# A three-layer DiT with a rotation: the first layer's work in another order, with another instruction for one column

**Profile.** One profiled execution on the slowest core, in us unless ns is written; L12 is line 12 of the kernel. 1 busy time (PEld: TensorE's weight loads), 2 busy tenths in 40 slices (PEclk: granted clock), 3 DMA queues, 4 the chain that ended last, 5 costly groups with the idle time before them and its releaser, 6 DMA issues.

```text
span 550.1 us, 8504 instructions
## 1 busy us (share of the span) xinstructions
PE 394.2 (72%) x3201; PEld 261.3 (47%) x3201; DVE 358.1 (65%) x1134; ACT 128.2 (23%) x222; POOL 165.6 (30%) x167
## 2 busy tenths in 40 slices
PE   2599987336281875565799878567688947897697
PEld 1445756234160654454345764245334734355337
DVE  4643249999999798895546795887556163466411
ACT  1021122000000101111233002685221203573230
POOL 3100773552708354501101414601300212132202
PEclk9996667676776877976699759689999968699899
DMA  8942300000010100011000030000000000000001
GB/s 202 225 95 51 67 0 2 4 8 5 7 12 0 12 7 8 11 13 12 0 0 2 0 92 1 0 1 3 1 0 2 1 0 0 1 2 3 1 0 43
DMA packets 27112, 12.33 MB, mean 22 GB/s; under 512 B 22136, under 2 KB 25760, under 8 KB 26992
## 3 DMA queue, kind: packets, MB, share of 16 engines
q1 hardware_dynamic: 26428, 10.47, 9.4%
q10 hardware_dynamic: 644, 1.33, 1.0%
HBM read 10.09 MB, written 1.70 MB: 21 GB/s over the span
## 4 chain that ended last, share of the span: by engine, by line
PE 45%; DVE 41%; issue 5%; ACT 3%; DMA 2%; POOL 2%; SPq 0%; DVEq 0%; POOLq 0%; ACTq 0%
PE ps L280 10%; PE ps L281 8%; DVE fcol L723 8%; PE ps L672 6%; DVE fcol L738 5%; PE ps L293 4%; DVE kexp L999 3%; PE ps L439 3%; PE ps L358 3%; PE ps L532 3%; PE ps L561 2%; DVE xn L863 2%; DVE rowmax L966 2%; DVE Pm L726 1%; PE ps L369 1%
## 5 line engine op out<-in xcount | busy, mean ns | idle before, releaser
L1307 POOL TENSOR_TENSOR x<-x,delta 128x144 f32<-128x144 f32 x48 | 23.5, 492 | 123.0 <-DVE delta L1023 66.6
L293 PE MATMUL ps<-W,ident 64*64 64x66 f32 x128 | 17.7, 273 | 54.0 <-DVE W L741 53.6
L293 PEld LDWEIGHTS ps<-W,ident 64*64 64x64 f32 x128 | 12.7, 170 | 66.6 <-DVE W L741 60.2
L280 PE MATMUL ps<-xmT,w 128*128 128x512 f32 (+1 forms) x60 | 35.2, 670 | 8.3 <-DVE xmT L878 8.3
L1332 POOL TENSOR_TENSOR kexp<-probs,qkv 128x2304 f32<-128x2304 f32 x4 | 24.4, 6097 | 46.6 <-ACT probs L1226 46.6
L672 PE MATMUL ps<-w,hT 128*128 128x144 f32 (+1 forms) x240 | 38.3, 323 | 0.0
L1370 POOL COPY vexp<-qkv 32x144 f32<-32x144 f32 x64 | 24.0, 375 | 45.5 <-ACT qkv L1177 41.8
L672 PEld LDWEIGHTS ps<-w,hT 128*128 128x128 f32 (+1 forms) x240 | 35.5, 218 | 1.6 <-issue 1.2
L1226 ACT ACTIVATE probs<-probs 128x512 f32<-128x512 f32 (+1 forms) x24 | 13.5, 561 | 94.7 <-DVE probs L970 84.6
L723 DVE SCALAR_TENSOR_TENSOR fcol<-W,RD,neg_below 64x1 f32<-64x1 f32 x32 | 35.3, 1103 | 0.0
L1332 POOL TENSOR_TENSOR hT<-probs,qkv 128x2304 f32<-128x2304 f32 x4 | 24.4, 6095 | 35.2 <-ACT probs L1226 29.6
(11 more groups left out here) (174 smaller groups left out, 915.5 us busy)
## 6 DMA issues: line engine op xcount, KB each, us to landing
kexp<-rot_w_dram SPq DMA_DIRECT2D x1, 2560.0 KB, 24.1
hT<-ada_w_dram SPq DMA_DIRECT2D x3, 540.0 KB, 7.8
w<-fc_w_dram SPq DMA_DIRECT2D x2, 432.0 KB, 15.4
w<-fc_w_dram SPq DMA_DIRECT2D x2, 360.0 KB, 15.2
wq<-qkv_w_dram SPq DMA_DIRECT2D x2, 324.0 KB, 14.1
x<-x_in_dram SPq DMA_DIRECT2D x2, 288.0 KB, 7.3
o_scratch<-kexp SPq DMA_DIRECT2D x32, 18.0 KB
o<-o_scratch SPq DMA_DIRECT2D x8, 72.0 KB, 1.9
```

The lines of the kernel that those rows point to most:

```text
L280: pe.matmul(dst, lhs(0, k0), rhs(0, k0), start=True, stop=False)
L293: mm = pe.matmul(ps[0:R, 7, ROW2 * i:ROW2 * i + stop - k], ident[0:R, k + i:k + i + 1].to_broadcast([R, R]), src[:, k:stop], start=True, s ...
L1307: g.tensor_tensor(x[:, t, :], x[:, t, :], delta[:, t % 4, :], ALU.add).then_inc(done, 1)
```

**Starting point.**

| what | us |
|---|---|
| median of 3 runs | 553.5 (550.11 to 555.0) |
| the profiled execution's own time | 552.35 |
| its span in the trace | 550.1 |
| TensorE busy | 394.2 (72%) |
| VectorE busy | 358.1 (65%) |
| GpSimd busy | 165.6 (30%) |
| ScalarE busy | 128.2 (23%) |

**Computes.**

```
x = x + gate_msa * proj(attention(modulate(layernorm(x), shift_msa, scale_msa)))
x = x + gate_mlp * fc2(gelu(fc1(modulate(layernorm(x), shift_mlp, scale_mlp))))
layer 0: attention of each token over its 16 heads (head against head)
layer 1: attention of each sequence over its 32 tokens, q and k layer-normalised
rotation: U, _ = qr(P);  R = expm(A(cond));  z = x U;  x = x + (z R - z) U^T
layer 2: as layer 1, without the normalisation of q and k
```

**Modification.** The first layer is planned anew; layers 1 and 2 keep their work.

- The gates, the modulations of layers 1 and 2 and the rotation generators no longer stand between the QKV tiles and the first stage. The generators stand in stage 1, the modulations (`modulate_attention`, `modulate_mlp_and_gates`) in stages 2 and 3. All eight QKV tiles stand ahead of the first stage, without chain steps between them.
- The chain gets a table, `CH_L0`, of three numbers for every stage (at its start, in its middle, late), and `CH_L1` is 2: two steps a stage in layer 1's attention, until the chain is done.
- `fcol` is formed by a `tensor_scalar` with two scalars from columns, and the second pivot row is written to PSUM.
- The summing matmuls have no chain step among them. The exponential's products run in stages 4 to 9, two a stage at first; four generators with their polynomial parts are made by VectorE in stage 4 (`generators`), and VectorE, not ScalarE, adds the first product to three of them.
- Gates are no longer spread by TensorE: ScalarE's queue stores them to `g_scratch`, and SP loads them, broadcast over the tokens, four transfers a layer (`load_gates`). Layer 1's four weight loads stand behind the `v_scratch` transfers in SP's queue.
- Products lie in other buffers (`prod_slot` and `prod_pv` apart from `rot_w` and `ada_w`), `o_heads` has eight slots, in `xn`, and GpSimd divides the heads (`normalise_heads`).

```diff
-CH_START, CH_QKV, CH_MOD, CH_GATES = 3, 1, 3, 1
-CH_SUM, CH_EXPM, CH_TAIL, CH_L1 = 2, 2, 0, 0
...
+CH_STATS, CH_APPLY = 1, 1
+CH_L0 = [(1, 1, 1), (1, 1, 1), (1, 1, 1), (1, 1, 1), (1, 1, 1), (1, 1, 1), (1, 1, 1), (1, 1, 1),
+ (1, 0, 1), (1, 0, 1), (1, 0, 1)]
+CH_L1 = 2
...
-EXPM_AT = [()] + [(0, 1)] + [(e,) for e in range(2, EXPM)]
+EXPM_AT = [(), (), (), (), (0, 1), (2, 3), (4, 5), (6, 7), (8,), (9,), ()]
...
-prod_slot = [prod_qk, hT_flat[:, 0:NP]]
-prod_pv = [hT_flat[:, NP:2 * NP], kexp_flat[:, NP:2 * NP]]
...
+prod_slot = [hT_flat[:, 0:NP], hT_flat[:, NP:2 * NP]]
+prod_pv = [qk_t[:, 0:NP], kexp_flat[:, 0:NP]]
+o_heads = xn
...
+    def load_gates(n):
+        sp.wait_ge(gate_st[n], 16)
+        for b in range(B):
+            src = g_dram[n].rearrange("(t b) f -> b t f", b=B)[b].unsqueeze(0).to_broadcast([TOK, T, 2 * D])
+            sp.dma_start(gates[TOK * b:TOK * b + TOK, n % 2].rearrange("p t g f -> p t (g f)"),
+                         src).then_inc(gate_ld[n], 16)
+    load_gates(0)
...
+    sp.dma_start(wq[0:ROWS_W, 1], qkv_w[1]).then_inc(ld_wq[1], 16)
+    for w, src in ((wp[0:ROWS_W], proj_w), (w1[0:ROWS_W], fc1_w), (w2, fc2_w)):
+        sp.dma_start(w[:, 1], src[1]).then_inc(ld_w[1], 16)
...
         for t in range(QKV_FIRST[n]):
-            if t == (1 if n == 1 else 0):
+            if t == (0 if n == 2 else 1):
                 ln_transpose(2 * n, 1)
             project_qkv(t)
-            if n == 0 and t >= HT:
-                chain(CH_QKV)
-        if n == 0:
-            pe.wait_ge(ld_const, 16 * 4)
-            pe.wait_ge(qkv_sb, T)
-            gates_by_sequence(0)
-            modulation(1)
-            gates_by_sequence(1)
-            rotation_generators()
-            modulation(2)
-            gates_by_sequence(2)
...
         for st in range(0 if n else ATT0):
+            first, mid, late = CH_L0[st]
+            chain(first)
             if 0 <= st - 3 < T:
                 o_transpose(st - 3)
             if st < T:
                 sum_products(st)
+            chain(mid)
             if 0 <= st - 3 < T:
                 project(st - 3)
             if st == 0:
-                for i in range(T):
-                    spread_gates(i)
-                    chain(share(CH_GATES, i, T))
-            elif st < EXPM:
+                chain(late)
+            elif st == 1:
+                rotation_generators(late)
+            elif st <= NB:
+                modulate_attention(st - 1)
+                modulate_mlp_and_gates(st - 1)
+                chain(late)
+            else:
                 for i, e in enumerate(EXPM_AT[st]):
-                    expm(e, share(CH_EXPM, i, len(EXPM_AT[st])))
-            else:
-                chain(CH_TAIL)
+                    expm(e, 0 if i else late)
+                if not EXPM_AT[st]:
+                    chain(late)
             if st == ATT0 - 2:
                 ln_transpose(2 * n + 1, 0)
...
-        f = mark(v.scalar_tensor_tensor(out=fcol[:, k:k + 1], in0=X[:, k:k + 1], scalar=RD[:, k:k + 1],
-                                        in1=neg_below[:, k:k + 1], op0=ALU.mult, op1=ALU.mult))
+        f = mark(v.tensor_scalar(fcol[:, k:k + 1], X[:, k:k + 1], RD[:, k:k + 1], neg_below[:, k:k + 1],
+                                 ALU.mult, ALU.mult))
...
-        row = mark(v.scalar_tensor_tensor(out=row2[:, 1:n1], in0=r1[:, 1:n1], scalar=piv[:, 1:2],
+        row = mark(v.scalar_tensor_tensor(out=r2[:, 1:n1], in0=r1[:, 1:n1], scalar=piv[:, 1:2],
...
-        invert(row2[:, 1:2], k + 1)
+        invert(r2[:, 1:2], k + 1)
...
-        link(v.scalar_tensor_tensor(out=fcol[:, k + 1:k + 2], in0=X[:, k + 1:k + 2], scalar=RD[:, k + 1:k + 2],
-                                    in1=neg_below[:, k + 1:k + 2], op0=ALU.mult, op1=ALU.mult))
+        link(v.tensor_scalar(fcol[:, k + 1:k + 2], X[:, k + 1:k + 2], RD[:, k + 1:k + 2],
+                             neg_below[:, k + 1:k + 2], ALU.mult, ALU.mult))
         live = X[:, k + 2:k + 2 + n2]
-        return v.scalar_tensor_tensor(out=live, in0=row2[:, 2:2 + n2], scalar=fcol[:, k + 1:k + 2], in1=live,
+        return v.scalar_tensor_tensor(out=live, in0=r2[:, 2:2 + n2], scalar=fcol[:, k + 1:k + 2], in1=live,
                                       op0=ALU.mult, op1=ALU.add)
...
+        if e == 0:
+            v.wait_ge(ex_ps, 1)
+            for buf, c in ((pol, cf[8]), (K2[:], cf[5]), (EF[:, 0], cf[2])):
+                ins = v.scalar_tensor_tensor(out=halves(buf), in0=pair_banks(EX0), scalar=-c, in1=halves(buf),
+                                             op0=ALU.mult, op1=ALU.add)
+            ins.then_inc(ex_poly, 1)
...
+    def generators():
+        v.wait_ge(ld_v, 32)
+        v.wait_ge(ld_const, 16 * 3)
+        for i, buf in enumerate((A, pol, K2[:], EF[:, 0])):
+            ins = v.tensor_tensor(buf, A2, pmask[:, i].unsqueeze(1).to_broadcast([P, PAIRS, R]), ALU.mult)
+        ins.then_inc(a_ready, 1)
...
-            for i in range(2):
-                hs = slice(HC * i, HC * i + HC)
-                link(v.tensor_reduce(dst[:, hs], prod[:, hs], AX.X, ALU.add))
-                chain(share(CH_EXPM, i, 2))
-            v.tensor_tensor(dst, dst, rinv[:, t % 2, :].unsqueeze(2).to_broadcast([P, HEADS, DH]),
-                            ALU.mult).then_inc(heads_out, 1)
+            dst = o_heads[:, t].rearrange("p (h d) -> p h d", h=HEADS)
+            v.tensor_reduce(dst[:, 0:HC], prod[:, 0:HC], AX.X, ALU.add)
+            chain(steps)
+            v.tensor_reduce(dst[:, HC:HEADS], prod[:, HC:HEADS], AX.X, ALU.add).then_inc(wsum_done, 1)
...
             if 1 <= st <= T:
                 sum_probs(st - 1)
             if st < T:
-                chain(CH_SUM)
                 shift_scores(st)
+            chain(mid)
             if 0 <= st - 3 < T:
                 gate1(st - 3)
+            if st == 4:
+                generators()
             if 1 <= st <= T:
-                weigh_heads(st - 1)
-            elif st == 0:
-                chain(CH_GATES)
-            elif st < EXPM:
-                chain(CH_EXPM)
+                weigh_heads(st - 1, late)
             else:
-                chain(CH_TAIL)
...
+            def normalise_heads(t):
+                g.wait_ge(wsum_done, t + 1)
+                g.wait_ge(rinv_done, t + 1)
+                dst = o_heads[:, t].rearrange("p (h d) -> p h d", h=HEADS)
+                g.tensor_tensor(dst, dst, rinv[:, t % 4, :].unsqueeze(2).to_broadcast([P, HEADS, DH]),
+                                ALU.mult).then_inc(heads_out, 1)
...
```

More of the change, by code:

```diff
@@ L204, in fused_blocks @@
         QKV_BANK = [[4 + t % 3 if t < QKV_FIRST[n] else 7 for t in range(T)] for n in range(NB)]
-        SPREAD_BANK = [2 + i % 3 if i < T else i % 2 for i in range(NB * T)]
+        V_BANK = 2
         O_BANK = (2, 3, 3)
@@ L322, in chain, with modulate_attention @@
                     chain_step(j)
-            def modulation(n):
+            def modulate_attention(n):
                 pe.wait_ge(ld_ada[n], 16)
                 if n >= 1:
-                    pe.wait_ge(ada_sb, n)
+                    pe.wait_ge(ada1_sb, n)
+                    pe.wait_ge(qkv_sb, T)
                 w = adaw[:, n % 2]
-                for i, kind in enumerate((0, 1, 3, 4)):
+                for i, kind in enumerate((0, 1)):
                     for c in range(2):
@@ L480, in _ @@
                 if n == 0:
-                    chain(CH_START)
+                    chain(CH_STATS)
                     pe.wait_ge(silu_done, 1)
-                    modulation(0)
+                    modulate_attention(0)
                 if n == 2:
@@ L893, in _ @@
                         v.tensor_tensor(x[:, t, :], x[:, t, :], ps[:, 6 + t % 2, 0:D], ALU.add).then_inc(x_rot, 1)
-                if n != 1:
+                if n == 0:
+                    ln_stats(0, 0)
+                    chain(CH_STATS)
+                    ln_apply(0, 0)
+                    modulation(0)
+                    ln_stats(0, 1)
+                    modulate(0, 0)
+                elif n == 2:
                     ln_stats(2 * n, 0)
@@ L1382, in _ @@
                 if n == 0:
-                    g.wait_ge(st_v, 16 * 2 * B)
-                    g.wait_ge(gate_ps, T * NB)
+                    for i in range(NB):
+                        g.wait_ge(gate_st[i], 16)
                     g.wait_ge(rstd_ready, 4)
@@ L1433 @@
     scale = 2.0 ** -SQUARINGS
-    ij = np.sign(np.arange(R)[None] - np.arange(R)[:, None])
+    ij = np.sign(np.arange(R)[None] - np.arange(R)[:, None]) * scale
+    eye = np.eye(R)
+    cf = [1.0 / factorial(i) for i in range(9)]
+    masks = np.stack([ij, cf[7] * ij + cf[6] * eye, cf[4] * ij + cf[3] * eye, ij + eye, eye], 1)
     arrays = {
```

290 lines of the change are left out of this document (130 added, 160 removed).

**After the run.** New time over old: 0.929, so faster.

The changed kernel takes 512.57 us (median of 4 runs, 511.61 to 516.48) against 552.47 us: a ratio of 0.929, 95% interval 0.9225 to 0.9356. The prediction said 512. The profiled execution took 512.76 us, its span 511.0, which is 39.1 us under the span before. That the sum came out so close is luck in part: the stretch up to the first MLP came out 7 us better than forecast, layer 1's attention 6 us worse and the first fc2 3 us worse, and these misses nearly cancel. Where a run lay over 1.5% above the fastest run of its kernel, as one of the four of experiment 4 did (531.1 us), it is left out of medians and intervals.

A forecast was written before the change was run, and what follows sets the result against it. Bound: fcol in the first attention, standing still behind GpSimd's products. First MLP 64 us earlier, its fc1 -6, layer 1's attention +37, its fc1 -7: -40 on 552.35, so 512 us; 8-in-10 range 487 to 548.

The forecast's parts named there:

- Start (-30 to the first weighing): Before the first attention's stages: work leaves the path, so the first weighing begins at 42.5 against 72.6, 30 us earlier.
- A step of 1.65 us: First layer's attention: one chain step on VectorE takes 1.65 us, 1.55 measured plus 0.1 for second pointer and PSUM row.
- The block goes: First layer's attention: fcol no longer waits for GpSimd's products, no step reading two SBUF tensors; 48 us of VectorE free.
- the block stays: Rival: fcol as tensor_scalar is still blocked by GpSimd, first-layer attention stages stay at 24 us, total 546; chance 0.16.
- Seven stages, 92 and 30.5 us: First layer's attention, first to last scores: seven stages of 13.2 us make 92, once-only extras add 30.5.
- between mid and late broadcast: First attention, stages 1 to 3: rotation generators add 2.5 us uncovered in stage 1, modulation and gates 2 each after.
- Tail, 38 us: From the first attention's last scores to the first MLP matmul: last weighing, heads' trip, projection and modulation take 38 us.
- fc2 at 0: First MLP's fc2: paced by a chain step a tile before and after, so a change of 0.
- Layer 1's attention at +37: Layer 1's attention: 20 chain steps take 43 us of VectorE, 6.7 of idle is filled, broadcasts add 1: +37 us.
- Layer 1's fc1 at -7: Layer 1's MLP: seven chain steps leave fc1, which goes from 27.5 us to layer 2's 20.5: -7.
- PE's queue holds everything up: Rival: chain broadcasts and work behind them wait in PE's order, first-layer stages stay at 24 us, total 565; chance 0.09.
- GpSimd sets the pace: Rival: PE and VectorE latencies hide behind GpSimd's products, first-attention stages take 12.45 us, total 488; chance 0.11.

The follow-up runs named there:

- experiment 4: The kernel before with only fcol made a tensor_scalar and the second pivot row put in PSUM, order as it was: 523.3 us, ratio 0.947.
- kernel 1: The changed kernel with both fcol instructions taken back to scalar_tensor_tensor (two SBUF tensors): 539.4 us, one run.
- kernel 2: The changed kernel with the second pivot row written to SBUF as before, fcol still a tensor_scalar: 529.0 us, one run.
- kernel 5: The changed kernel with CH_L1 at 0, all 20 chain steps taken out of layer 1's attention to later places: 512.0 us, ratio 0.9258.
- kernel 8: The changed kernel with the first exponential product started behind the first generator pass and taken by ScalarE ahead of the polynomial passes: 500.4 us, ratio 0.9055.

**Why the prediction held, and where it did not.**

**Start (-30 to the first weighing).** The first weighing begins at 41.29, 42.5 was said; the first sum ends at 39.77, 41 was said. This held to 1.2 us.

**A step of 1.65 us.** 35.73 to 37.40 is 1.67. The row written to PSUM takes 0.28 us where it took 0.27, and `fcol` 0.26 for 0.20. This held.

**The block goes.** Right, for the reason given only in part: "no step of the chain on `W` reads two SBUF tensors" is needed (kernels 1 and 2), but not enough, as the two-number form shows. The rival "the block stays" was thus closer than its 0.16 tells: a column of two would have met it. Its price was off as well: it put stages at 24 us and the time at 546; with the block (kernel 1) they are 20.5 us, and the time is 539.4. Before, they were 21.9 us on the mean from sum to sum, and only four of the seven about 24. By the prediction's sums the removed block was worth 34 us (546 less 512) and the rest of the change 6; measured are 27 to 29 and 11 to 13.

**Seven stages, 92 and 30.5 us.** They took 116.5, 6 less. The terms that were doubtful came out: `o_transpose(0)` 4.25 for 4.5, the generator passes 8.0 (99.41 to 107.40) for 9, stages 4 and 5 together 30.5 + 16.5 where 13.2 + 17 and 13.2 + 4 were said. The step that failed is the 6.5 us for generators and modulations "between mid and late broadcast" in stages 1 to 3. The half of the head reduction that stands on VectorE at that place hides them but for 0.5, 0.2 and 0.5 us of idle. That and the earlier start give most of the 7.4 us by which the stretch came out shorter. The sign named for stages 1 and 2, products of one kind 13 to 16 us apart on GpSimd, was met once: the weighings begin at 41.29, 59.89 and 73.14.

**Tail, 38 us.** 156.27 to 195.02 is 38.8. This held.

**fc2 at 0.** It took 2.9 us more. Before, the second tile stood 1.8 us behind the first; now the first three tiles are 3 us apart from the start, a step each. The term was put at 0 because steps pace fc2 before and after, and that they would do so from the first tile on was left out. The clock granted there was 0.59; in kernels 5 and 8, with 0.73, the stretch was 30.1 us, so some 1.3 us of the 2.9 may be the clock.

**Layer 1's attention at +37.** It is +43. The step that failed: "6.7 of idle can be filled". Three kernels on a line at 2.13 us a step show that on balance nothing was filled. VectorE's waits there (for the scores and the projection on TensorE, for ScalarE's copies and means, for the normalisation at the end) add up to 18.0 us without steps (kernel 5) and 16.5 with 20; why the steps did not fall into them stays open. The upper bound, 45, held; "nearly full" did not, for VectorE is busy for 87.6 of 110 us.

**Layer 1's fc1 at -7.** It is -7.0.

**"PE's queue holds everything up."** This rival is out: the stages are 16.6 us on the mean, and it needed 22.5. **"GpSimd sets the pace."** This one is out for the changed kernel, in which GpSimd waits for VectorE for 4 to 12 us in every stage but one; three of these places on its timeline, the one exception in the middle:

```profile
59.49 0.43 POOL L1324 TENSOR_TENSOR xn<-xn,rinv 128x144 f32<-128x144 f32 x1 [6.77 <-DVE xn L1003]
...
72.75 0.43 POOL L1324 TENSOR_TENSOR xn<-xn,rinv 128x144 f32<-128x144 f32 x1 [1.39 <-DVE xn L1003]
...
150.81 0.43 POOL L1324 TENSOR_TENSOR xn<-xn,rinv 128x144 f32<-128x144 f32 x1 [4.15 <-DVE xn L1003]
```

**What to carry to other kernels.**

Before trusting a cheap VectorE instruction beside a long GpSimd pass, count its SBUF tensors and its width: in these kernels an instruction with two SBUF tensors stood still, and so did a `tensor_scalar` from SBUF to SBUF of two or eight numbers a partition, and the profile names the culprit by a maximum far above its median. Stretched time is not cost: of 60 us only 27 reached the end, so price a removed wait by the stage it sits in and by what is late next. And when work is moved, price it at the new place: a step of the same chain cost 0.5 to 2.9 us, and moving half of the steps won 16 us where moving all won nothing.

**What was not expected.**

A `tensor_scalar` from SBUF to SBUF stands still behind GpSimd's product at two numbers (up to 6.19 us) and at eight (3.70), not at one (0.26). And layer 1's attention, in which TensorE pauses for VectorE with every step, was granted 0.59 with 20 steps, 0.65 with ten, 0.87 with none; the straight line of 2.13 us a step does not tell how much of a step is VectorE's work (1.95 by busy time, 38.9 us for 20) and how much the slower TensorE. That was not separated.
